# Side work placed by minimum distances, two column buffers and fewer small transfers in a fused AFNO and FFN kernel

### What does this kernel compute?

```python
def conv(x, w1, b1, w2, b2):            # 8 blocks of 48 channels
    xf = rfft2(x, axes=(1, 2), norm='ortho')          # xr, xi: (B, 64, 33, 8, 48)
    o1r = gelu(xr @ w1[0] - xi @ w1[1] + b1[0])       # exact gelu, @ per block
    o1i = gelu(xi @ w1[0] + xr @ w1[1] + b1[1])
    o2r = softshrink(o1r @ w2[0] - o1i @ w2[1] + b2[0], 0.01)
    o2i = softshrink(o1i @ w2[0] + o1r @ w2[1] + b2[1], 0.01)
    return irfft2(o2r + 1j * o2i, s=(64, 64), axes=(1, 2), norm='ortho')

def ffn(t, w_in, b_in, w_out):          # 384 -> 1536 -> 384
    return gelu(t @ w_in.T + b_in) @ w_out

x = x + conv(layernorm(x, eps=1e-6), w1, b1, w2, b2)
t = x.reshape(4, 4096, 384)
out = (t + ffn(layernorm(t, eps=1e-5), w_in, b_in, w_out)).reshape(x.shape)
```

### Which lines change?

The fixed items of a batch stay where they are. The other side items are placed by a simulation over the half tiles: each kind has predecessors with a minimum distance in half tiles (`after`), W-DFTs and H-DFTs also an opening half tile (`PACE_W`, `PACE_G`), and a half tile takes at most one item of TensorE. W-DFTs go first, and the phases of images may overlap. The columns have two buffers in all images, x is normalised in place in three buffers (five in the prologue), and the first W-DFT of image 1 stands in the prologue. The real and imaginary rows of spectrum and inverse lie beside each other in DRAM, so a batch is stored or loaded with two transfers where four were used; the shuffle moves two chunks with four transfers where one chunk took four. In the prologue the weight loads come one step later, and so do the steps on them.

```diff
-XBUF = 4
+XBUF = 3
...
-            + on(HD, 0, 1) + on(L2, 2, 0) + on(L2, 2, 1) + on(L1, 1, 0) + on(L1, 1, 1) + on(HD, 0, 2) + on(LO, 1, 0)
-            + on(L2, 2, 2) + on(LO, 1, 1) + on(L2, 2, 3) + on(HD, 0, 3) + ny(NHD, 0, 0) + on(L1, 1, 2) + on(L1, 1, 3)
-            + ny(NL1, 1, 0) + ny(NL2, 2, 0) + ny(NL2, 2, 1) + ny(NLO, 1, 0))
+            + on(HD, 0, 1) + on(L2, 2, 0) + on(SH, 0, 0) + on(L2, 2, 1) + on(L1, 1, 0) + on(L1, 1, 1) + on(HD, 0, 2)
+            + on(LO, 1, 0) + on(L2, 2, 2) + on(LO, 1, 1) + on(L2, 2, 3) + on(HD, 0, 3) + ny(NHD, 0, 0) + on(L1, 1, 2)
+            + on(L1, 1, 3) + on(SH, 0, 1) + ny(NSH, 0, 0) + ny(NL1, 1, 0) + ny(NL2, 2, 0) + ny(NL2, 2, 1) + ny(NLO, 1, 0))
...
-    out += [(VL, 0, 0), (IW, 0, 0), (IW, 0, 1), (AG, 0, 0), (NX, 0, 0), (XH, 0, 0)]
-    return out
-
-
-def image_work(b):
-
-    n0 = b * PER_IMG
-    out = [(XL, n0, 0), (XL, n0 + 1, 0), (GAP, 0, 2), (ST, n0, 0), (GAP, 0, 1), (NM, n0, 0), (GAP, 0, 1)]
-    for i in range(PER_IMG):
-        n, rest = n0 + i, PER_IMG - 1 - i
-        out += [(WD, n, 0)]
-        if i > 0:
-            out += [(YS, n - 1, 0)]
-        if rest > 0:
-            out += [(ST, n + 1, 0)]
-        if rest > 1:
-            out += [(XL, n + 2, 0)]
-        out += [(WD, n, 1)]
-        if rest > 0:
-            out += [(NM, n + 1, 0)]
-    out += [(GAP, 0, 1), (YS, n0 + PER_IMG - 1, 0), (CL, n0, 0), (GAP, 0, 4)]
-    groups = list(range(n0, n0 + PER_IMG))
-    for s in range(len(groups) + 3):
-        for item in chain(s, groups):
-            out += [item]
-            if item[0] == (NHD if nyq(n0 + s) else HD) and item[1] in (n0 + s, b) and (item[0] == NHD or item[2] == 3):
-                if s + 1 < len(groups):
-                    out += [(CL, n0 + s + 1, 0)]
+    out += [(XL, PER_IMG, 0), (XL, PER_IMG + 1, 0), (XL, PER_IMG + 2, 0), (VL, 0, 0), (ST, PER_IMG, 0), (NM, PER_IMG, 0)]
+    out += [(IW, 0, 0), (IW, 0, 1), (AG, 0, 0), (NX, 0, 0), (WD, PER_IMG, 0), (WD, PER_IMG, 1), (XH, 0, 0)]
     return out
 
...
-SPANS = {1: ((0, 0), (7, 4)), 2: ((7, 8), (15, 4)), 3: ((15, 8), (23, 4))}
+PACE_W = {1: (0, 3), 2: (156, 6), 3: (310, 9)}
+PACE_G = {1: (24, 12), 2: (200, 18), 3: (376, 20)}
+STAGES = (IH, NL2, L2, NL1, L1, NHD, HD)
+EARLY = (CL, XL, SH, NSH, YS, VS, LO, NLO)
+LATE = (ST, NM)
+
+
+def after(kind, n, q):
+
+    img = n * PER_IMG
+    if kind == XL:
+        return [(WD, n - XBUF, 1, 1)]
+    if kind == ST:
+        return [(XL, n, 0, 3)]
+    if kind == NM:
+        return [(ST, n, 0, 2)]
+    if kind == WD:
+        return [(NM, n, 0, 1), (YS, n - 2, 0, 1), (YS, n - 1, 0, 0)] if q == 0 else [(WD, n, 0, 1)]
+    if kind == YS:
+        return [(WD, n, 1, 1)]
+    if kind == CL:
+        return [(CL, n - 1, 0, 1), (HD, n - 2, 3, 1)] + [(NHD, (n - 2) // PER_IMG, 0, 1)] * nyq(n - 2) + [(YS, n + PER_IMG - 1, 0, 2)] * nyq(n)
+    if kind == HD:
+        return [(HD, n, q - 1, 1), (CL, n, 0, 3), (SH, n - 1, q // 2, 2), (HD, n - 1, 3, 1)]
+    if kind == SH:
+        return [(HD, n, 2 * q + 1, 1), (L1, n - 1, 2 * q + 1, 1)]
+    if kind == L1:
+        return [(L1, n, q - 1, 1), (SH, n, q // 2, 2), (LO, n, q - 2, 0), (LO, n - 1, 2 + q, 0), (L1, n - 1, 3, 1)]
+    if kind == LO:
+        return [(L1, n, q, 1), (L2, n - 1, q // 2 * 2 + 1, 1)]
+    if kind == L2:
+        return [(L2, n, q - 1, 1), (LO, n, q // 2 * 2 + 1, 1), (IH, n - 1, q % 2, 1), (L2, n - 1, 3, 1)] + [
+                    (NL2, (n - 1) // PER_IMG, q, 1)] * (nyq(n - 1) and q < 2)
+    if kind == IH:
+        return [(IH, n, 0, 1)] * q + [(L2, n, 2 + q, 2), (VS, n - 1, q, 2), (IH, n - 1, 1, 1)] + [
+            (NL2, n // PER_IMG, 1, 2)] * nyq(n)
+    if kind == VS:
+        return [(IH, n, q, 1)]
+    if kind == NHD:
+        return [(HD, img, 3, 1)]
+    if kind == NSH:
+        return [(NHD, n, 0, 1)]
+    if kind == NL1:
+        return [(NSH, n, 0, 2)]
+    if kind == NLO:
+        return [(NL1, n, 0, 1)]
+    return [(NLO, n, 0, 1), (L2, img, 2 + q, 1)] + [(NL2, n, 0, 1)] * q
 
 
 def slots():
-    at = {(n, m, half): [] for n in range(NBATCH) for m in range(MT) for half in range(2)}
+    keys = sorted((n, m, half) for n in range(NBATCH) for m in range(MT) for half in range(2))
+    at = {key: [] for key in keys}
     for n in range(NBATCH):
-        for (m, half), items in fixed(n).items():
-            at[n, m, half] += items
-    for b, (first, last) in SPANS.items():
-        free = [k for k in sorted(at) if first <= (k[0], 2 * k[1] + k[2]) < last and not any(i[0] == IW for i in at[k])]
-        todo = image_work(b)
-        total = sum(i[2] if i[0] == GAP else uses(i[0]) * (i[0] in ON_PE) for i in todo)
-        done = 0
-        for item in todo:
-            pos = free[min(done * len(free) // total, len(free) - 1)]
-            if item[0] == GAP:
-                done += item[2]
-                continue
-            at[pos] += [item]
-            if item[0] in ON_PE:
-                done += uses(item[0])
+        for place, items in fixed(n).items():
+            at[(n,) + place] += items
+    todo, opens = {}, {}
+    for b in range(1, B):
+        for i in range(PER_IMG):
+            n = b * PER_IMG + i
+            for kind, parts in ((XL, 1), (ST, 1), (NM, 1), (WD, 2), (YS, 1), (CL, 1), (HD, 4), (SH, 2), (L1, 4), (LO, 4),
+                                (L2, 4), (IH, 2), (VS, 2)):
+                for q in range(parts):
+                    todo[kind, n, q] = b
+            opens[WD, n, 0] = PACE_W[b][0] + i * PACE_W[b][1]
+            opens[HD, n, 0] = PACE_G[b][0] + i * PACE_G[b][1]
+        for kind, parts in ((NHD, 1), (NSH, 1), (NL1, 1), (NLO, 1), (NL2, 2)):
+            for q in range(parts):
+                todo[kind, b, q] = b
+    for item in prologue():
+        todo.pop(item, None)
+    put = {}
+    busy = False
+    for p, key in enumerate(keys):
+        def ready(item):
+            return p >= opens.get(item, 0) and all(
+                pred[0:3] not in todo and p >= put.get(pred[0:3], -99) + pred[3] for pred in after(*item))
+
+        def take(kinds):
+            for item in sorted(i for i in todo if i[0] in kinds and ready(i)):
+                at[key] += [item]
+                put[item] = p
+                del todo[item]
+
+        for kind in EARLY:
+            take([kind])
+        was, busy = busy, any(i[0] in ON_PE for i in at[key])
+        pick = [i for i in todo if i[0] in ON_PE and not busy and ready(i) and not (i[0] in PAIRED and key[2] == 1 and was)]
+        if pick:
+            best = min(pick, key=lambda i: (i[0] != WD, todo[i], i[1] if i[0] in (IH, L2, L1, HD) else i[1] * PER_IMG,
+                                            STAGES.index(i[0]) if i[0] in STAGES else 0, i[2]))
+            at[key] += [best]
+            put[best] = p
+            del todo[best]
+            busy = True
+        for kind in LATE:
+            take([kind])
...
-    Y = nc.dram_tensor("spectrum_w", [2, H, B, HALF, 2 * C], F16, kind="Internal").ap()
-    V = nc.dram_tensor("inverse_h", [2, H, B, HALF, C], F32, kind="Internal").ap()
+    Y = nc.dram_tensor("spectrum_w", [B, HALF, 2, H, 2 * C], F16, kind="Internal").ap()
+    V = nc.dram_tensor("inverse_h", [B, HALF, 2, H, C], F32, kind="Internal").ap()
...
-        stage_x = sb("stage_x", [P, 4, TPB, C])
-        x1n = stage_x[:, 2:4]
-        win_raw = stage_x[:, :, :, :].rearrange("p b t c -> p (b t c)")[:, 0:MT * C].rearrange("p (m c) -> p m c", m=MT)
+        stage_x = sb("stage_x", [P, XBUF, TPB, C])
+        win_raw = stage_x[:, :, :, :].rearrange("p b t c -> p (b t c)").rearrange("p (m c) -> p m c", m=MT)
...
-        cols_sb = sb("cols", [P, UG, 2 * C], F16)
-        gf = sb("gf", [P, 2, CCH, 2, FQ], F16)
-        l1in = sb("l1in", [P, 2, NB, FQ], F16)
+        cols_sb = sb("cols", [P, 2, UG, 2 * C], F16)
+        gf = sb("gf", [P, CCH, 2, 2, FQ], F16)
+        l1in = sb("l1in", [P, NB, 2, FQ], F16)
...
-            return y1[:, 0] if g < PER_IMG and g % 2 == 1 else cols_sb[:, :, :]
+            return cols_sb[:, g % 2]
...
-                if XBUF <= n < PER_IMG:
-                    sp.wait_ge(s1_norm, (n - XBUF + 1) * TPB)
+                if PBUF <= n < PER_IMG:
+                    sp.wait_ge(wdft_done, (n - PBUF + 1) * 2 * TPB)
+                elif PER_IMG <= n < PER_IMG + XBUF:
+                    sp.wait_ge(win_T, KT * MT)
                 elif PER_IMG <= n:
-                    sp.wait_ge(s1_norm, max(n - 1, PER_IMG) * TPB)
-                    sp.wait_ge(win_T, KT * MT)
-                sp.dma_start(x1t(n), x_tiles[n]).then_inc(x1_in[n % (XBUF if n < PER_IMG else 2)], DMA)
...
-                    for r in range(2):
-                        i = th * 2 + r
-                        sp.dma_start(rows_of(Y, n, r, th), y1[i * HALF:(i + 1) * HALF, p]).then_inc(y_stored[p], DMA)
+                    sp.dma_start(rows_of(Y, n, th), y1[th * HT:(th + 1) * HT, p]).then_inc(y_stored[p], DMA)
...
-                held = g - 2 if g < PER_IMG else g - 1
+                held = g - 2
...
```

(158 more changed lines are left out.)

1 line of the change is left out of this document (removed).

### Where does the old version spend its time?

One profiled execution on the slowest core, in us unless ns is written; L12 is line 12 of the kernel. 1 busy time (PEld: TensorE's weight loads), 2 busy tenths in 40 slices (PEclk: granted clock), 3 DMA queues, 4 the chain that ended last, 5 costly groups with the idle time before them and its releaser, 6 DMA issues.

```text
span 2328.6 us, 34980 instructions
## 1 busy us (share of the span) xinstructions
PE 2063.8 (89%) x13732; PEld 1138.8 (49%) x13732; DVE 1194.0 (51%) x2370; ACT 849.7 (36%) x1407; POOL 174.2 (7%) x303
## 2 busy tenths in 40 slices
PE   3585878999899878999899987899899999999999
PEld 0563335555555334555555533455555555555554
DVE  7465554454455554545445565454445545454553
ACT  5364432443434332433344344243333432222221
POOL 2153110000000110000000011000000000000000
PEclk8797889999999988999999998999999999999999
DMA  8654363324332544222343354432322322322220
GB/s 240 184 160 138 94 168 91 92 84 108 85 85 75 156 136 126 62 82 82 97 121 89 90 142 110 114 106 58 106 86 85 89 82 64 73 77 60 55 67 29
DMA packets 274176, 235.72 MB, mean 101 GB/s; under 512 B 127316, under 2 KB 261592, under 8 KB 274012
## 3 DMA queue, kind: packets, MB, share of 16 engines
q1 hardware_dynamic: 273996, 233.46, 36.5%
q10 hardware_dynamic: 16, 0.02, 0.0%
HBM read 106.79 MB, written 75.50 MB: 78 GB/s over the span
## 4 chain that ended last, share of the span: by engine, by line
PE 66%; DMA 10%; SPq 8%; DVE 7%; ACT 3%; POOL 3%; issue 3%; DVEq 0%; POOLq 0%; ACTq 0%
PE bank L1228 27%; PE bank L1240 24%; PE bank L1077 8%; SPq L469 5%; DMA cols<-spectrum_w 3%; PE bank L1067 3%; PE bank L1141 3%; DVE stats L669 2%; ACT stage_x L916 2%; DMA x<-x_dram 2%; DMA out_dram<-x 1%; POOL rstd L597 1%; DMA stage_x<-x_dram 1%; SPq L542 1%; DMA region_in<-x3s 1%
## 5 line engine op out<-in xcount | busy, mean ns | idle before, releaser
L1240 PE MATMUL bank<-wout_hi,region_out 128*128 128x384 f16 x3072 | 821.8, 330 | 0.0
L1228 PE MATMUL bank<-region_in,win_hi 128*128 128x512 f16 x2304 | 712.9, 392 | 24.9 <-DMA region_in<-x3s 24.9
L1051 ACT ACTIVATE region_out<-bank,bin_sb,down 128x512 f32<-128x512 f32 x384 | 298.3, 777 | 813.9 <-PE bank L1228 811.3
L1240 PE MATMUL bank<-wout_lo,region_out 128*128 128x384 f16 x1536 | 505.7, 329 | 0.0
L1228 PE MATMUL bank<-region_in,win_lo 128*128 128x512 f16 x1152 | 450.8, 391 | 0.0
L1240 PEld LDWEIGHTS bank<-wout_hi,region_out 128*128 128x128 f16 x3072 | 303.7, 99 | 258.1 <-issue 69.3
L839 DVE TENSOR_SCALAR region_out<-region_out,up 128x512 f16<-128x512 f32 x384 | 184.7, 481 | 403.9 <-ACT region_out L1051 403.7
L1228 PEld LDWEIGHTS bank<-region_in,win_hi 128*128 128x128 f16 x2304 | 219.7, 100 | 285.0 <-issue 80.2
L841 DVE SCALAR_TENSOR_TENSOR region_out<-region_out,up 128x512 f16<-128x512 f32 x384 | 288.5, 751 | 13.6
L1240 PEld LDWEIGHTS bank<-wout_lo,region_out 128*128 128x128 f16 x1536 | 152.1, 99 | 97.0 <-issue 5.6
L762 DVE SCALAR_TENSOR_TENSOR gf<-bank,gf 96x512 f16<-96x512 f32 x128 | 87.7, 685 | 204.0 <-ACT gf L937 203.9
(11 more groups left out here) (92 smaller groups left out, 1555.6 us busy)
## 6 DMA issues: line engine op xcount, KB each, us to landing
x<-x_dram SPq DMA_DIRECT2D x36, 768.0 KB, 5.0
spectrum_w<-y SPq DMA_DIRECT2D x128, 192.0 KB, 3.5
l1in<-gf SPq DMA_DIRECT2D x512, 48.0 KB, 2.0
out_dram<-x SPq DMA_DIRECT2D x32, 768.0 KB, 3.8
inverse_h<-y SPq DMA_DIRECT2D x62, 384.0 KB
region_in<-inverse_h SPq DMA_DIRECT2D x124, 192.0 KB
stage_x<-x_dram SPq DMA_DIRECT2D x27, 768.0 KB, 6.9
cols<-spectrum_w SPq DMA_DIRECT2D x27, 768.0 KB, 4.6
```

Source lines behind the costliest of these rows:

```text
L1051: act.activation(h32[m % HBUF], bank[m % 2][:, 0:NT], ACT.Gelu, bias=bin_sb[:, m:m + 1], scale=down[:, 0:1]).then_inc(gelu_done, 1)
L1228: mm = pe.matmul(bank[m % 2][:, 0:NT].rearrange("p (t n) -> p t n", t=TPB), w[:, k, hid], xa[:, s, :, k], start=(i == 0), stop=(i == last))
L1240: mm = pe.matmul(bank[2 + t][:, 0:C], h16[m % HBUF][:, s, t * P:(t + 1) * P], w[:, m], start=(m == 0 and part == 0), stop=(m == MT - 1 and ...
```

### How fast was the old version?

| | |
|---|---|
| time, median of 3 runs | 2330.93 us (2326.88 to 2333.09) |
| profiled execution, its own time | 2330.37 us |
| span of the trace | 2328.6 us |
| TensorE (PE) busy | 2063.8 us, 89 % |
| VectorE (DVE), ScalarE (ACT) busy | 1194.0 us, 849.7 us |
| GpSimd (POOL) busy | 174.2 us |
| mean granted TensorE clock | 0.944 of full speed |
| shuffle transfers l1in<-gf | 512 of 48 KB, 2.0 us to landing |
| spectrum stores / inverse loads | 128 of 192 KB / 124 of 192 KB |

### Did it help?

The edit saved 4.2% of the run time.

The changed kernel takes 2232.06 us (median of 4 runs, 2230.4 to 2237.88) where the kernel before, run beside it, takes 2331.35 us (2326.88 to 2333.09). The ratio is 0.9581, with a 95 % interval of 0.9559 to 0.9604: 4.2 % faster. The profiled execution took 2237.88 us.

What follows compares the result with a forecast made beforehand. The prediction took TensorE, with its waits for normalised x and columns between FFN products, to set the time. Waits, transposed x, clock and new waits sum as 2331 - 95 - 8 - 30 + 8 = 2206 us, range 2150 to 2264.

Steps and rivals of the forecast that it cites:

- TensorE's waits between FFN products set the time: After about 227 us, TensorE's waits for normalised x (71.4 us) and columns (58.2 us) set the end; about 95 us return.
- The normalise stood too close to its W-DFT: Normalise and W-DFT stand back to back, each wait some 3 us; the change puts at least half a tile between.
- A column load now has a buffer of its own: Column loads before H-DFTs get three half tiles and their own buffer, starting one group ahead; column waits were 58.2 us.
- The first 227 us stay within 5 us: The first part, working image 0 with the FFN idle up to about 227 us, was to stay within 5 us.
- New waits take back 8 us: Layer 1 waits for two shuffle chunks instead of one, and columns land in smaller pieces: 8 us lost.
- 30 us of lost clock come back: Stretches with such waits ran at lower clock, 0.91 against 1.00 in one; of an estimated 60 us, 30 return.
- 8 us of the wait for transposed x are filled: The next image's W-DFT fills part of the wait for the first transposed x (24.9 us for that kind): 8 us.
- The strongest way to the other side: Spread side work puts 0.4 us waits into some 400 half tiles, keeping the clock below 1.00: 2345 us; chance of slower 0.06.

### Why the prediction held in its sum, and which steps did not

SyncE issues all transfers in program order, in one list. The main cause of the 4.2 % is when transfers and normalises are started: TensorE waits 2.8 us instead of 71.3 for the normalised x and 3.2 us instead of 58.2 for columns. The place of the normalise is the largest single effect: with it alone put back the changed kernel takes 3.9 % more. The place of the transfers and their number share the rest. With the old placement put back, the rest of the change still made the kernel 2.5 % faster (ratio 0.9755), and with each spectrum store, inverse load and shuffle transfer cut in two on top of that it was 0.7 % slower than before (1.0070). With the new placement and the transfers cut in two it was 2.6 % faster (0.9737). So, in per cent of the time before, the new placement brings 1.7 with half as many transfers and 3.3 with the old number; halving the number brings 1.6 with the new placement and 3.2 with the old. They overlap in the waits for columns, which both take away: 77.5 us with neither, 43.5 with fewer transfers alone, 3.2 with the new placement whatever the number. The placement as a whole brings less than the normalise alone because it also made new waits for the shuffle. What is left over, the buffers, the layout, the reordered first part and the shuffle by two chunks, costs 0.7 % by itself.

The prediction was 2206 us with a range of 2150 to 2264 us, and 2232 us came out. Its steps:

- **TensorE's waits between FFN products set the time, some 130 us of them have two causes, and about 95 come back.** The place was right and the size low: the waits for the normalised x fell from 71.3 to 2.8 us and those for columns from 58.2 to 3.2 us, 123.5 us together.
- **The normalise stood too close to its W-DFT.** Right, and shown by itself: with only each normalise put back into the half tile of its W-DFT the changed kernel takes 2327.68 us (ratio 0.9957), 3.9 % more, and waits 68.8 us for it. Third x buffer and in-place normalise were there in that run.
- **A column load now has a buffer of its own, so it starts one group ahead instead of behind the last H-DFT that reads the one buffer.** The one buffer was not what held the load in the kernel before: the list waited for it during 1.4 us in all. The list stood at the shuffle, which waited for layer 1 (555.1 us in all), and every transfer ahead of the load took about 0.6 us of the list. With one buffer, and the column load merely ahead of the last shuffle in the list, the kernel before falls to 2301.64 us (0.9839) and its column waits from 58.2 to 33.7 us. With two buffers, the old placement and the old number of transfers they are 77.5 us. So a second buffer alone is not enough. Whether the new placement needs it is not shown, since no run has the new placement with one; its list waits 75.7 us for the two buffers, so one would probably hold it longer. The Trainium skill, page "DMA: Bandwidth & Descriptors", section "Anatomy of one DMA — SWDGE (gpsimd) path", says that DMA engines do not wait on semaphores and that any such wait happens on the issuing sequencer before dispatch; the trace agrees, with those 555.1 us of waits on SyncE's list.
- **The number of transfers was no term of the sum.** Cutting each spectrum store, inverse load and shuffle transfer in two again costs the changed kernel 1.6 %, of which 12.5 us are in the part before the FFN starts. "The first 227 us stay within 5 us" held (first FFN product at 227.41 us before, 230.67 after) only because halving the transfers offset the other edits there: with the transfers cut in two that product ran at 243.17 us, and with the old placement too at 249.37 us.
- **New waits take back 8 us.** This is the step that failed. Layer 1 waits 59.7 us for the shuffle after 227 us and layer 2 waits 14.1 us for its input, 73.8 us together. The prediction looked for the cause in merged chunks and landing times. For most of layer 1's wait it was the list again: a shuffle behind two transposes that wait for the FFN's normalised input and take 3.3 us to issue. With only the transposes two half tiles later in the list the wait is 17.4 us and the kernel takes 2176.15 us (ratio 0.9312), 2.8 % less than the changed kernel. The placement counts half tiles of TensorE between its own items, but the fixed items stand first in each half tile of the list. The 14.1 us of layer 2 stay in that run, and no run explains them.
- **30 us of lost clock come back.** Right in size: busy time for the same 13732 matmuls fell by 33.9 us and the mean granted clock rose from 0.944 to 0.962. One figure on the way was high: a clock 0.09 lower costs some 15 us in the stretch named, where TensorE was busy for 169 of the 200 us, and not 18.
- **8 us of the wait for transposed x are filled.** That wait fell from 24.9 to 11.7 us, but the W-DFT placed in it took little of it: the one wait at the start is 11.7 us against 13.4 before. The other 11.5 us were six later waits, which are nearly gone with the old placement too (12.1 us in all).
- **The strongest way to the other side, small waits in some 400 half tiles at 0.4 us each, 2345 us.** Those terms make 160 us, and 2206 and 160 are 2366, so the 2345 is not their sum. Such waits did come, with 14.1 us in 18 waits of layer 2, but the clock rose all the same.

That the sum came out within 26 us is in part luck. New waits were sized 66 us too low. Against them stood the two main waits, sized 28.5 us too low, those for transposed x, 5 us too low, and the clock, 4 us too low.

Not settled is how the 0.7 % splits between the two column buffers, the in-place normalise, the layout, the first part and the shuffle by two chunks; only the later start of the FFN (22 us with the old number of transfers) points to the first part.

### What carries over to other kernels?

Where one engine issues all transfers in program order, find what its list waits for before adding a buffer: an entry that waits delays everything behind it (here the list stood 555.1 us at shuffles and 1.4 us for the buffer), and each issue takes its share of the list (0.6 us here, for 48 KB as for 96 KB). When work is placed by minimum distances, the distance must cover the fixed entries that stand ahead of it in that list too. A waiting entry is best put behind the entries that are ready: two transposes put behind the shuffles gave 2.8 % here.

### What did the runs show of the hardware?

One issue on SyncE's list took 0.6 us at the median for 48 KB and for 96 KB of the shuffle (600 and 601 ns), and the larger transfer landed after 2.6 us instead of 2.0; with the changed placement and 48 KB it was 2.0 us as well. With the same 13732 matmuls TensorE's busy time went from 2073.3 us at a mean granted clock of 0.934 (old placement, transfers cut in two) over 2029.9 us at 0.962 to 2005.8 us at 0.973 (transposes later): idle time and busy time fell together. In the changed kernel with only the normalise put back the time rose by 88 us for 66 us of waits, and 25.7 us of it were busy time at a mean granted clock of 0.948 instead of 0.962.
